# Quarter-wise coding, a centre-only normalisation and three smaller reorderings in a decoder-layer kernel on 8 cores

**Profile.** One profiled execution on the slowest core, in us unless ns is written; L12 is line 12 of the kernel. 1 busy time (PEld: TensorE's weight loads), 2 busy tenths in 40 slices (PEclk: granted clock), 3 DMA queues, 4 the chain that ended last, 5 costly groups with the idle time before them and its releaser, 6 DMA issues.

```text
span 292.4 us, 4756 instructions; the slowest of 8 cores (291.2 to 292.4 us)
## 1 busy us (share of the span) xinstructions
PE 279.6 (96%) x1825; PEld 231.1 (79%) x1825; DVE 240.4 (82%) x351; ACT 192.8 (66%) x270; POOL 54.4 (19%) x38
## 2 busy tenths in 40 slices
PE   8998999999998999999999898999999999999993
PEld 8877888888876887887877655887898888989992
DVE  3676898874688999999899789999898998987812
ACT  2534956768948748867789655775878867776510
POOL 0091082023111110954770000000000000000000
PEclk9999999999999999999999999999999999999997
DMA  6989459593874012039069999969999999980002
GB/s 155 310 292 324 176 184 287 178 251 110 219 284 143 2 30 115 1 124 267 7 170 304 338 325 337 338 184 268 327 331 295 375 328 309 332 289 3 0 0 74
DMA packets 16662, 61.29 MB, mean 210 GB/s; under 512 B 1440, under 2 KB 6240, under 8 KB 12544
## 3 DMA queue, kind: packets, MB, share of 16 engines
q1 hardware_dynamic: 16640, 60.99, 65.3%
HBM read 60.46 MB, written 0.52 MB: 209 GB/s over the span
## 4 chain that ended last, share of the span: by engine, by line
PE 69%; DVE 16%; DMA 8%; issue 2%; SPq 2%; POOL 1%; ACT 1%; DVEq 0%; ACTq 0%
PE bank L510 31%; PE bank L549 13%; PE bank L825 11%; DMA xtile<-x 4%; PE bank L590 4%; DMA a_raw<-gu_a 4%; PE bank L607 3%; DVE ext_lo L1171 2%; PE bank L580 2%; PE bank L629 2%; DVE base_lo L1171 1%; DVE neg_max L1288 1%; DVE pT_lo L1293 1%; SPq L452 1%; DVE ext_lo L1179 1%
## 5 line engine op out<-in xcount | busy, mean ns | idle before, releaser
L1171 DVE TENSOR_TENSOR ext_lo<-ext_raw,w_hi 128x2048 fp32r<-128x2048 f32 (+2 forms) x19 | 42.5, 2242 | 5.4 <-ACT w_hi L897 5.2
L897 ACT ACTIVATE w_hi<-base_raw 128x2048 fp32r<-128x2048 f32 (+1 forms) x20 | 38.3, 1922 | 11.4 <-DMA base_raw<-watt 5.4
L1171 DVE TENSOR_TENSOR base_lo<-base_raw,w_hi 128x2048 fp32r<-128x2048 f32 (+1 forms) x18 | 41.1, 2292 | 4.9 <-ACT w_hi L897 4.5
L897 ACT ACTIVATE w_hi<-ext_raw 128x2048 fp32r<-128x2048 f32 (+2 forms) x19 | 35.7, 1879 | 6.7 <-PE bank L792 3.7
L959 ACT ACTIVATE prob<-bank,neg_max 128x512 f32<-128x512 f32 x32 | 22.1, 691 | 10.2 <-DVE neg_max L1288 10.2
L510 PE MATMUL bank<-w_hi,x3T_hi 128*128 128x512 f32 (+1 forms) x88 | 24.0, 394 | 0.3 <-ACT x3T_hi L1066 0.3
L1293 DVE SCALAR_TENSOR_TENSOR pT_lo<-bank,pT_hi 128x512 f16<-128x512 f32 x32 | 21.9, 685 | 2.5 <-ACT pT_hi L965 2.2
L510 PE MATMUL bank<-w_hi,x3T_lo 128*128 128x512 f32 (+1 forms) x88 | 23.5, 388 | 0.0
L510 PE MATMUL bank<-w_hi,xT_hi 128*128 128x512 f32 x80 | 22.0, 397 | 0.6 <-ACT w_hi L897 0.4
L965 ACT ACTIVATE pT_hi<-bank 128x512 f16<-128x512 f32 x32 | 19.1, 598 | 4.5 <-PE bank L590 4.3
L510 PE MATMUL bank<-w_hi,xT_lo 128*128 128x512 f32 x80 | 21.8, 394 | 0.0
(11 more groups left out here) (190 smaller groups left out, 618.2 us busy)
## 6 DMA issues: line engine op xcount, KB each, us to landing
base_raw<-watt SPq DMA_DIRECT2D x12, 1024.0 KB, 9.0
ext_raw<-wgu SPq DMA_DIRECT2D x12, 1024.0 KB, 11.3
base_raw<-wgu SPq DMA_DIRECT2D x8, 1024.0 KB, 12.3
ext_raw<-wdown SPq DMA_DIRECT2D x7, 1040.0 KB, 13.9
base_raw<-wdown SPq DMA_DIRECT2D x4, 1040.0 KB, 13.0
c_raw<-ctx SPq DMA_DIRECT2D x8, 512.0 KB, 7.8
base_raw<-watt SPq DMA_DIRECT2D x8, 512.0 KB, 7.9
gb_raw<-gu_b SPq DMA_DIRECT2D x5, 384.0 KB, 10.9
```

Source lines behind the costliest of these rows:

```text
L897: nc.scalar.activation(w_hi[:, c % NW, 0:width(c)], raw(c)[:, 0:width(c)], ACT.Copy).then_inc(w_hi_made, 1)
L1171: nc.vector.tensor_tensor(low(c)[:, 0:n], raw(c)[:, 0:n], w_hi[:, c % NW, 0:n].bitcast(F32), ALU.subtract).then_inc(low_made["V"], 1)
```

**Timings so far.**

| | before |
|---|---|
| median time (3 runs) | 296.1 us |
| lowest to highest | 294.57 to 310.55 us |
| profiled execution: its time | 294.27 us |
| profiled execution: span of the slowest core | 292.4 us |
| TensorE matmul busy | 279.6 us (96%) |
| VectorE busy | 240.4 us (82%) |
| ScalarE busy | 192.8 us (66%) |
| GpSimd busy | 54.4 us (19%) |
| chain that ended last: PE, DVE, DMA | 69%, 16%, 8% |
| granted TensorE clock, lowest and highest of the cores | 0.993, 1.000 |

**Task.**

```python
x = x + attn(layernorm(x), Wq, Wk, Wv, Wo)         # 32 heads of 32, 512 tokens, width 1024
n = layernorm(x)
x = x + fake_quant(n) @ fake_quant(ctx)            # codes clip(round(v / s + z), 0, 255), ctx 1024 x 1024
h = layernorm(x)
gate = h @ gate_w.T + (h @ gate_a.T) @ gate_b.T    # 2752 hidden units, rank 16
up = h @ up_w.T + (h @ up_a.T) @ up_b.T
hidden = silu(gate) * up
x = x + hidden @ down_w.T + (hidden @ down_a.T) @ down_b.T
```

**Change tried.**

- GpSimd makes the low half of chunk 0 only, VectorE that of chunk 1; TensorE turns both remaining input tiles after the low products of chunk 0.
- In the attention slots the maximum of head 3 moves one slot forward, a quarter split of chunk 10 two slots back, and the probabilities of the last head are turned in a bank of their own.
- The codes are made, turned and copied in quarters of 256 columns; ScalarE copies all four; TensorE takes the products as quarters come, and the row sums after them.
- The third normalisation subtracts the mean only and lets TensorE start on that; the factor rstd is applied in the SiLU (as its scale) and in the product with the up values. The spare matmuls there go from 65 to 38.
- The low parts of gu_a, and one quarter split, move behind the low parts of the turned rows; the first block's gated product is taken two chunks of splits earlier.

```diff
 
-LOW = ["G" if c < 2 or O0 <= c < NATT else "V" for c in range(NCH)]
...
              O0 + 3: (28, 29, 30, 31), O0 + 4: (34, 34, 34, 34), O0 + 5: (36, 36, 37, 37), O0 + 6: (39, 39, 40, 40)}
-LOW_SLOT = {9: (5, 5, 6, 6), 10: (8, 10, 12, 14), 11: (16, 18, 20, 22), NATT: (35, 36, 37, 38),
+LOW_SLOT = {9: (5, 5, 6, 6), 10: (10, 10, 12, 14), 11: (16, 18, 20, 22), NATT: (35, 36, 37, 38),
...
 COLUMN_SLOT = 42
 KEY_SLOTS = QUARTERS * NG
 EARLY_SUMS = 33
+FIRST_LAST = HG - 1
 NSLOT = 44
-WARM = (140, 20, 65)
+WARM = (140, 20, 38)
 
 
...
 
+def turned_bank(i):
+
+    return P_BANK[i % HG] if i < NH - 1 else S_BANK[0]
+
+
 def same_bank(i):
 
-    return max((n for n in range(i) if P_BANK[n % HG] == P_BANK[i % HG]), default=-1) + 1
+    return max((n for n in range(i) if turned_bank(n) == turned_bank(i)), default=-1) + 1
 
...
                         project(c, t, (2,))
-                    if pair[0] == 0:
-                        turn_x(2 + c)
+                    if pair[0] == 0 and c == 0:
+                        turn_x(2)
...
             keep_warm(WARM[1], 2)
 
 
-            for h in range(2):
-                pe.wait_ge(coded, h + 1)
-                for k in range(KCH):
-                    last = pe.transpose(bank[6 + h][:, :].bitcast(BF16)[:, k * P:(k + 1) * P],
-                                        code[:, (KCH * h + k) * P:(KCH * h + k + 1) * P], ident_b[:, :])
+            def turn_codes(i):
+
+                pe.wait_ge(coded, i + 1)
+                wait(pe, q1_out, i - 1)
+                for k in range(2 * i, 2 * i + 2):
+                    last = pe.transpose(bank[6 + i % 2][:, :].bitcast(BF16)[:, k % 2 * P:(k % 2 + 1) * P],
+                                        code[:, k * P:(k + 1) * P], ident_b[:, :])
                 last.then_inc(code_turned, 1)
-            for h in range(2):
-                for half in range(2):
-                    if h == 0:
-                        pe.wait_ge(q1_out[half], 1)
-                    if (h, half) == (0, 1):
-                        for k in range(NK):
-                            last = pe.matmul(bank[6][:, 0:2], q1T[:, k, :], ones[:, 0:2], start=(k == 0), stop=(k == NK - 1))
-                        last.then_inc(row_done, 1)
-                    for k in range(KCH * half, KCH * (half + 1)):
-                        last = pe.matmul(bank[C_BANK[h]][:, :], q1T[:, k, :], q2[:, k, h * HALF:(h + 1) * HALF],
-                                         start=(k == 0), stop=(k == NK - 1))
-                last.then_inc(prod_done, 1)
+
+            def code_product(i, h):
+
+                pe.wait_ge(q1_out, i + 1)
+                for k in range(2 * i, 2 * i + 2):
+                    last = pe.matmul(bank[C_BANK[h]][:, :], q1T[:, k, :], q2[:, k, h * HALF:(h + 1) * HALF],
+                                     start=(k == 0), stop=(k == NK - 1))
+                if i == 3:
+                    last.then_inc(prod_done, 1)
+
+            turn_codes(0)
+            turn_codes(1)
+            code_product(0, 0)
+            turn_codes(2)
+            code_product(0, 1)
+            turn_codes(3)
+            code_product(1, 0)
+            code_product(2, 0)
+            code_product(3, 0)
+            for i in range(1, 4):
+                code_product(i, 1)
+            for k in range(NK):
+                last = pe.matmul(bank[6][:, 0:2], q1T[:, k, :], ones[:, 0:2], start=(k == 0), stop=(k == NK - 1))
+            last.then_inc(row_done, 1)
             keep_warm(WARM[2], 7)
 
...
-            for h in range(2):
+            def column_copy(h):
                 act.wait_ge(col_done, h + 1)
                 nc.scalar.activation(colsum[:, h * HALF:(h + 1) * HALF], bank[SUM_BANK[h]][:, :], ACT.Copy).then_inc(col_made, 1)
+
+            column_copy(0)
             act.wait_ge(code_affine, 1)
             cols = slice(HALF, D)
             nc.scalar.activation(xn[:, cols], bank[Y_BANK[1]][:, :], ACT.Identity, scale=CSC, bias=CBI).then_inc(code_scaled, 1)
-            act.wait_ge(code_turned, 1)
-            nc.scalar.activation(q1T[:, 0:KCH, :], bank[6][:, :].bitcast(BF16)[:, 0:HALF].rearrange("p (k t) -> p k t", k=KCH),
-                                 ACT.Copy).then_inc(q1_out[0], 1)
+            for i in range(4):
+                act.wait_ge(code_turned, i + 1)
+                nc.scalar.activation(q1T[:, 2 * i:2 * i + 2, :],
+                                     bank[6 + i % 2][:, :].bitcast(BF16)[:, 0:2 * P].rearrange("p (k t) -> p k t", k=2),
+                                     ACT.Copy).then_inc(q1_out, 1)
+                if i == 0:
+                    column_copy(1)
             act.wait_ge(a_loaded, 16)
...
             root(4, KC + 1)
-            nc.scalar.activation(warm[:, 0:1], warm[:, 1:2], ACT.Silu)
             for h in range(2):
                 act.wait_ge(x3_turned, h + 1)
                 nc.scalar.activation(x3T_hi[:, KCH * h:KCH * (h + 1), :],
                                      bank[4 + h][:, :].rearrange("p (k t) -> p k t", k=KCH), ACT.Copy).then_inc(x3_hi_made, 1)
+            nc.scalar.activation(warm[:, 0:1], warm[:, 1:2], ACT.Silu)
             lora_high(0)
             split_high(NATT + 4)
...
                 n = block_width(b)
-                nc.scalar.activation(sil[:, 0:n], bank[gate_bank(b)][:, 0:n], ACT.Silu).then_inc(sil_made, 1)
+                if b == 0:
+                    act.wait_ge(x3_scaled, 1)
+                nc.scalar.activation(sil[:, 0:n], bank[gate_bank(b)][:, 0:n], ACT.Silu,
+                                     scale=rstd[:, KC + 1:KC + 2]).then_inc(sil_made, 1)
...
 
-            for c in range(2):
-                split_low(c)
+            split_low(0)
...
+                if meanwhile:
+                    meanwhile()
                 nc.vector.tensor_scalar(shift[:, at], mv[:, at, 0], -1.0, None, ALU.mult)
                 link(nc.vector.tensor_scalar(var[:, at], mv[:, at, 1], EPS, None, ALU.add))
                 dve.wait_ge(ln_dev, k)
...
+            def centre(n, dst, src):
+                for h in range(2):
+                    cols = slice(h * HALF, (h + 1) * HALF)
+                    nc.vector.tensor_scalar(dst[:, cols], src[:, cols], mv[:, n, 0:1], None,
+                                            ALU.subtract).then_inc(ln_x[0], 1)
...
-                    maximum(n)
+                    if n != FIRST_LAST:
+                        maximum(n)
+                if i == EXP_LAG[2]:
+                    maximum(FIRST_LAST)
...
-            split_low(0)
+            split_low(1)
             x_low(2)
             x_low(3)
...
-            for h in range(2):
-                cols = slice(h * HALF, (h + 1) * HALF)
-                if h == 0:
-                    dve.wait_ge(code_affine, 1)
-                    link(nc.vector.tensor_scalar(xn[:, cols], bank[Y_BANK[0]][:, :], CSC, CBI, ALU.mult, ALU.add))
+            dve.wait_ge(code_affine, 1)
+            for i in range(4):
+                cols = slice(i * HALF // 2, (i + 1) * HALF // 2)
+                if i < 2:
+                    link(nc.vector.tensor_scalar(xn[:, cols], bank[Y_BANK[0]][:, cols], CSC, CBI, ALU.mult, ALU.add))
                 else:
                     dve.wait_ge(code_scaled, 1)
                 link(nc.vector.tensor_scalar(xn[:, cols], xn[:, cols], 0.0, QMAX, ALU.max, ALU.min))
...
                 dve.wait_ge(col_made, h + 1)
-                if h == 1:
-                    dve.wait_ge(code_turned, 2)
-                    nc.vector.tensor_copy(q1T[:, KCH:NK, :],
-                                          bank[7][:, :].bitcast(BF16)[:, 0:HALF].rearrange("p (k t) -> p k t", k=KCH)
-                                          ).then_inc(q1_out[1], 1)
...
-            dve.wait_ge(ga_hi, 1)
-            nc.vector.tensor_tensor(a_lo[:, :, :], a_raw[:, :, :], a_hi[:, :, :].bitcast(F32),
-                                    ALU.subtract).then_inc(ga_lo, 1)
...
-            norm_root(4, n3)
-            link(norm_step(n3, rstd[:, n3:n3 + 1]))
-            normalise(n3, xn, xres)
-
-            dve.wait_ge(row_done, 1)
-            link(nc.vector.tensor_scalar(KDD, bank[6][:, 0:1], D2, KDD, ALU.mult, ALU.add))
-            link(nc.vector.tensor_scalar(KDD, KDD, S12, None, ALU.mult))
-            split_low_quarter(NATT + 2, 2)
+            norm_root(4, n3, meanwhile=lambda: centre(n3, xn, xres))
+            norm_step(n3, rstd[:, n3:n3 + 1]).then_inc(x3_scaled, 1)
+
             for h in range(2):
                 dve.wait_ge(x3_hi_made, h + 1)
                 dst = (slice(None), slice(KCH * h, KCH * (h + 1)))
                 nc.vector.tensor_tensor(x3T_lo[dst], bank[4 + h][:, :].rearrange("p (k t) -> p k t", k=KCH),
                                         x3T_hi[dst].bitcast(F32), ALU.subtract).then_inc(x3_lo_made, 1)
 
+            dve.wait_ge(row_done, 1)
+            link(nc.vector.tensor_scalar(KDD, bank[6][:, 0:1], D2, KDD, ALU.mult, ALU.add))
+            link(nc.vector.tensor_scalar(KDD, KDD, S12, None, ALU.mult))
```

(27 more changed lines are left out.)

**Estimate beforehand.** Outside five spots TensorE was taken to set the pace (96% busy, 69% of the chain); savings of 0.9 + 0.9 + 0.6 + 1.3 + 0.8 + 0.3 = 4.8 us from 296.1 us gave 291.3 us, range 288.8 to 294.8 us.

**Effect.** Faster: a run takes 1.5% less time than it did.

The changed kernel takes 290.17 us (median of 6 runs) beside 295.34 us for the kernel before on the same chip; the ratio is 0.9852, with a 95% interval of 0.9817 to 0.9887, or about 4.4 us. The ratio leaves out the slow executions (up to 321.83 us before and 307.25 us after), and the medians do not. The six experiment kernels ran on two other chips, where the kernel before takes 307.14 and 307.50 us. There TensorE was granted less clock: from 210 to 240 us it was 0.81 to 0.87 on all cores of the second chip, and 0.81 on one die of the first. So their times are compared only with others of the same chip, and stretches with the result's where the clock was 1.00.

A forecast was written before the change was run, and what follows sets the result against it.

The forecast's parts named there:

- The start: First input tile: with chunk 1 on VectorE, GpSimd is done near 18.5 us and TensorE's 0.90 us idle goes; 0.9 us.
- The last head: Last attention head: its own bank removes TensorE's 0.97 us wait for the previous head's low part; 0.9 us.
- the first slots: First attention slots, reordered: worth perhaps 0.3 us.
- The normalisation: Third normalisation: centred rows can follow the aggregate at 183.17 + 0.21 us rather than at 184.71 us; 1.3 us.
- The way to end slower that was named: Feed-forward start: 38 spare matmuls and VectorE's backlog idle TensorE, its clock falls; about 11 us of work at half speed, near 302 us.
- The coding: Codes and product additions: moving a_lo's 0.96 us away on VectorE, less some dispatch, shortens the path; 0.6 us.
- The first gated block: First gated product: TensorE waits for hid behind two VectorE splits; taken earlier it should cost nothing; 0.8 us.
- The milder way to end slower: VectorE, busy almost without a gap from 178 to 203 us, keeps its backlog and swallows the last three terms; near 294 us.

**Why the prediction was right, and where steps of it failed.**

**The main cause.** The kernel is faster by 1.5% (ratio 0.9852) because TensorE, which sets the pace, is no longer held up at four places by work of VectorE, at one of them also by its own spare matmuls. By medians of 8 cores, 1.35 us come from the third normalisation, 1.10 us from the last head, 0.74 us from the start, 0.74 us from the first gated block and 0.22 us from the coding; that is 4.15 us. With the normalisation whole again and 65 spare matmuls the kernel took 304.40 us, and with the last head in the shared bank again 304.40 us, on a chip where the kernel with only the codes put back to halves took 303.25 us. So each of the first two parts is worth 1.15 us of the kernel's time by these medians, with runs that scatter by 1 to 2.6 us. Behind the first gated block both kernels take the same time (84.03 and 83.98 us), so what TensorE gained it kept.

**The start, forecast 0.9 us, measured 0.74 us.** The forecast was that without GpSimd's second split VectorE's small operation would be short again and the input tile in time. It was: 0.17 us in place of 2.37 us, and no wait of TensorE. Before, on all 8 cores the operation ended within 0.03 us of GpSimd's second split, whether it took 2.17 or 3.10 us. The Trainium skill, page "SBUF — State Buffer", section "SBUF: two separate sides", says that GpSimd and VectorE's operations in a two-port mode share one pair of ports, which the first to start holds for its whole instruction. The trace agrees, with these ends. No run put this part back; the cause is read from the two traces.

**The last head, forecast 0.9 us and 0.3 us for the first slots, measured 1.10 us together.** The sum is near, but by luck, as two errors cancel. With the shared bank alone put back, TensorE waited 0.98 us again and the stretch grew by 1.16 us, more than the 0.9 us forecast. The reordered first slots, forecast at 0.3 us without a row behind it, are worth nothing: with them in place and the shared bank back, the stretch took 92.02 us on cores at full clock, beside 91.94 us before.

**The normalisation, forecast 1.3 us, measured 1.35 us.** Right, with a condition that the forecast did not name. With 65 spare matmuls in place of 38 and nothing else changed the kernel took 304.41 us, as long as with the whole normalisation: the rows, from which only the mean is subtracted, were ready, and the matmuls that keep TensorE busy stood ahead of them in its queue. The cut from 65 to 38 is not a detail of the change; without it this part gains nothing. Of the 1.35 us, 0.18 us are not explained by the forecast: they are an idle moment of VectorE behind its reciprocal, 0.22 us before and 0.03 us with the whole normalisation put back. The part itself is worth 1.17 us. The way to end slower that was named, a fall of the clock for want of spare matmuls, did not come about: the clock stayed at 1.00 from 100 to 240 us.

**The coding, forecast 0.6 us, measured 0.22 us: this step failed.** It said that moving a_lo, the 0.96 us in which VectorE makes the low parts of gu_a, away from the additions would shorten the path. It took the length of this work for its price. But the path ran through TensorE: on a core of before, with a_lo in its old place, the second addition still waited 0.18 us for the last product. With codes in halves and a_lo moved, the first addition came 0.26 us earlier than with quarters and the aggregate no earlier (11.05 and 11.03 us behind the statistics). What remains is the row sums, which took 0.20 us of TensorE between the products and now stand behind them. That they are the cause is argued from these two numbers; they were not moved alone. The step also had the first quarter reach TensorE about a microsecond sooner. The first codes were turned 0.53 us sooner (174.27 - 170.02 = 4.25 us behind the statistics, in place of 176.71 - 171.93 = 4.78 us), and that did not shorten the path either.

**The first gated block, forecast 0.8 us, measured 0.74 us.** The size was right, the mechanism only half, and that the two agree is partly luck. The forecast took away a wait that was there before, 0.49 us of idle TensorE. In fact the change first makes this wait larger: TensorE starts the feed-forward layer 1.35 us sooner, and a_lo and a quarter split have moved behind that start. With only the gated product put back at its old place the stretch from the first gate product to the turning of the gated block took 19.27 us in place of 17.49 us, and the kernel 305.63 us in place of 303.93 us. So taking this product earlier is worth 1.70 us on that chip. With TensorE at full clock it should be worth more: the 19.27 us are VectorE's and did not follow TensorE's clock, and the changed kernel takes 16.46 us there, so an estimate is 2.8 us. The 0.74 us measured are what is left once the moved work is paid. The milder way to end slower, that VectorE's backlog swallows the last three terms, was the right fear: without this line it would have swallowed all of them. From the statistics of the attention output to the turning of the gated block it then takes 32.52 us, beside 32.03 us before the change and 29.71 us with all of it.

**The total.** The forecast was 291.3 us from 296.1 us, 4.8 us less; measured were 290.17 us from 295.34 us, and by the ratio about 4.4 us less. The parts add up to 4.15 us, 0.65 us under the forecast: 0.4 us are the coding, 0.3 us the first slots and 0.2 us the start, while the last head gave 0.2 us more than forecast. That the total came nearer than the parts is luck: the piece behind the start of the last addition, which no step was about, was 0.4 us shorter in the trace after (3.47 us in place of 3.89 us, medians), and it varies between the cores of one execution by more than that.

**What to carry to other kernels.**

When a stage in front of the pacing engine is shortened, look at what stands in that engine's own queue ahead of the new work: filler that was sized for the old wait turns the gain into nothing, here all of 1.15 us. Work moved off one stretch lands in the next; check that the next has room for it, or move its first needed result forward too. Before pricing work that is moved away, look for what the next instruction would wait for without it: here the second addition waited for TensorE's last product, so 0.96 us moved on VectorE gave nothing.

**What the runs showed that was not expected.**

Cutting a transfer between engines into smaller pieces started TensorE 0.4 us sooner (first product 5.48 us behind the statistics of the attention output in place of 177.79 - 171.93 = 5.86 us) and moved the end of the stretch by 0.02 us, since the last piece came later: its copy ended 7.15 us behind the statistics, in place of 6.52 us with halves. Measured stretch by stretch, where the clock is 1.00, the cores of one execution mostly agree to 0.1 us (first shuffle to statistics 91.89 to 91.96 us before), while their first shuffle alone varies from 79.25 to 80.52 us; so differences of 0.2 us can be told in one profiled execution.
